# Local attention's bias pass in two rounded parts on row tiles, with VectorE's copy of the turned values moved behind the next pair's maxima

## What was changed

The bias map, with the masks in it, is kept as two tiles of a rounded float type (F32R): the rounded sum, and what the rounding left over. VectorE makes the second part with one more operation on the same PSUM bank. The one-hot keys are copied into two such tiles by ScalarE, one of them negated, and the bias pass is four matmuls of the rounded type (two parts by two images) instead of two of plain float32. The tiles lie in memory that the routed attention uses later. In passes 1 to 13, VectorE's copy of the turned values of pair p + 1 comes after the maxima of pair p + 2 instead of before them.

```diff
-        b_map = arena[:, COLS:2 * COLS].rearrange("p (a n r c) -> p a n r c", a=2, r=BR, c=BC)
-        b_blk = arena[:, COLS:2 * COLS].rearrange("p (a n q) -> p a n q", a=2, q=BR * BC)
+        h_st = sb("h_st", [P, 2, 2, 2, NPOS], F32R)
+        b_st = h_st[:, 0].rearrange("p w a (n q) -> p w a n q", q=BR * BC)
+        b_map = b_st.rearrange("p w a n (r c) -> p w a n r c", c=BC)
+        b_top = h_st.bitcast(F32)[:, 0].rearrange("p w a (n r c) -> p w a n r c", r=BR, c=BC)
+        k_st = h_st[:, 1, 0, :, 0:NKEY].rearrange("p w (r c) -> p w r c", c=KC)
...
-                for h in range(2):
-                    mm = nc.tensor.matmul(ps[:, 2 * xb + h, 0:NKEY], b_blk[C * h:C * h + C, a, blk, :],
-                                          onehot[C * h:C * h + C, :, 0:KC], start=False, stop=True)
+                for part in range(2):
+                    for h in range(2):
+                        mm = nc.tensor.matmul(ps[:, 2 * xb + h, 0:NKEY], b_st[C * h:C * h + C, part, a, blk, :],
+                                              k_st[C * h:C * h + C, part], start=False, stop=(part == 1))
...
-            pe.wait_ge(S["k_loaded"], 32)
+            pe.wait_ge(S["keys_set"], 2)
             pe.wait_ge(S["q_copied"], 1)
-            pe.wait_ge(S["bias_added"], 2)
+            pe.wait_ge(S["bias_added"], 4)
...
                 if p < 3:
-                    pe.wait_ge(S["bias_added"], p + 2)
+                    pe.wait_ge(S["bias_added"], 2 * p + 4)
...
+            act.wait_ge(S["k_loaded"], 32)
+            for part in range(2):
+                nc.scalar.mul(k_st[:, part], onehot[:, :, 0:KC], 1.0 - 2 * part).then_inc(S["keys_set"], 1)
             square(0, 3)
...
+                raw = ps[:, BBANK[2 * a + half], :].rearrange("p (n r c) -> p n r c", r=BR, c=8)
                 nc.vector.tensor_tensor(
-                    b_map[:, a, :, :, cols],
-                    ps[:, BBANK[2 * a + half], :].rearrange("p (n r c) -> p n r c", r=BR, c=8),
+                    b_map[:, 0, a, :, :, cols], raw,
                     masks_xy.rearrange("p (n r c) -> p n r c", n=1, r=BR)[:, :, :, cols]
                     .broadcast_to([P, NBLK, BR, 8]), ALU.add).then_inc(S["bias_added"], 1)
+                dve.wait_ge(S["bias_added"], 4 * a + 2 * half + 1)
+                nc.vector.scalar_tensor_tensor(
+                    b_map[:, 1, a, :, :, cols], b_top[:, 0, a, :, :, cols], -1e29, raw,
+                    ALU.max, ALU.subtract).then_inc(S["bias_added"], 1)
...
             for p in range(1, NPAIR - 2):
                 normalise(p + 1)
-                copy_values(p + 1)
                 if p < 3:
                     add_bias(1, p - 1)
                 maxima(p + 2)
+                copy_values(p + 1)
                 add_mixed(p)
```

More of the change, by code:

```diff
@@ L97, in build @@
         q_blk = arena[:, 0:COLS].rearrange("p (a n q) -> p a n q", a=2, q=BR * BC)
-        b_map = arena[:, COLS:2 * COLS].rearrange("p (a n r c) -> p a n r c", a=2, r=BR, c=BC)
-        b_blk = arena[:, COLS:2 * COLS].rearrange("p (a n q) -> p a n q", a=2, q=BR * BC)
-        v_pad = arena[:, 2 * COLS:2 * COLS + n_v].rearrange("p (a h w) -> p a h w", a=2, w=WP)
+        h_st = sb("h_st", [P, 2, 2, 2, NPOS], F32R)
[3 more added lines that the diff above has]
+        k_st = h_st[:, 1, 0, :, 0:NKEY].rearrange("p w (r c) -> p w r c", c=KC)
+        v_pad = arena[:, COLS:COLS + n_v].rearrange("p (a h w) -> p a h w", a=2, w=WP)
         prt = arena.rearrange("p (a b c q) -> p a b c q", a=2, b=2, c=NKC)
@@ L123, in build @@
         vo_bd = sb("vo_bd", [P, P])
-        h_st = sb("h_st", [P, 2, 2, 2, NPOS], F32R)
         g_st = sb("g_st", [P, 2, 2, NPOS], F32R)
@@ L140, in build @@
         names = """x0_loaded x1_loaded eye_loaded w_loaded c_loaded m_loaded t_loaded mean_loaded s_loaded zeroed w_zeroed eps_set
-            idle_set centre_ready centred centre_copied squared var_ready std_ready normed wk_turned wk_copied tab_ready tab_copied masks_set pads_set k_loaded q_ready q_copied
+            idle_set centre_ready centred centre_copied squared var_ready std_ready normed wk_turned wk_copied tab_ready tab_copied masks_set pads_set k_loaded keys_set q_ready q_copied
             v_ready v_copied bias_ready bias_added v_staged scores_ready
```

## The program it belongs to

```python
def local_attention(x, wq, wk, wv, rel_x, rel_y):      # x: (4, 64, 32, 32), normalised over channels
    xp = pad(x, 3)
    q, k, v = wq @ xp, wk @ xp, wv @ xp                # 1x1 projections, 64 channels
    win_q = q[:, :, 3:35, 3:35]                        # the 32 x 32 centre
    bias_x = einsum('bgxhw,xk->bhwk', qx, rel_x)       # 7 values for each position
    bias_y = einsum('bgyhw,yk->bhwk', qy, rel_y)       # 7 values for each position
    logits = einsum('bchw,bchwkl->bhwkl', win_q, patches_7x7(k))
    logits = logits + bias_x[..., None, :] + bias_y[..., :, None]
    attn = softmax(logits over the 49 neighbours)
    return einsum('bhwkl,bchwkl->bchw', attn, patches_7x7(v))

x = x + local_attention(ln(x), ...)
t = tokens(x)
t = t + routed_steps(ln(t), ...)   # 33 steps; each picks weights by an argmax, then attention and/or MLP
return from_tokens(t)
```

## Where the time went without the edit

| what | us |
|---|---|
| median of 3 runs (lowest to highest) | 245.65 (245.62 to 247.22) |
| the profiled execution | 245.56 |
| its span | 243.4 |
| TensorE busy in the span | 229.4 (94%) |
| VectorE busy in the span | 159.9 (66%) |
| ScalarE busy in the span | 151.0 (62%) |
| TensorE busy, 60 to 80 us | 20.00 of 20.00 |
| bias matmuls (line 452), busy | 11.1, 64 records |
| copy of the turned values (line 1086), busy | 8.8, 16 times |
| adding the masks to the bias (line 1052), busy | 2.8, 4 times |

### Its profile

The page is one execution under the profiler, slowest core; times in us unless marked ns, Lnnn a source line. Parts: engine busy times, 40 slices in busy tenths (PEclk is TensorE's granted clock), DMA queues, the critical chain, the costliest instruction groups (busy, mean ns, idle before and its releaser), DMA issues.

```text
span 243.4 us, 5399 instructions
## 1 busy us (share of the span) xinstructions
PE 229.4 (94%) x2001; PEld 155.4 (64%) x2002; DVE 159.9 (66%) x300; ACT 151.0 (62%) x291; POOL 25.5 (10%) x37
## 2 busy tenths in 40 slices
PE   7979989999999999999999999999999999998991
PEld 3348567656777655422476777887888888885330
DVE  1155646677866626844669999897778778762642
ACT  2653643564566693544659989879887766782641
POOL 9600231121222000520000000000000000000000
PEclk9999999999999999999999999999999999999998
DMA  6600000000000000000100000000000000000016
GB/s 152 135 0 3 3 3 1 4 0 3 1 0 3 0 19 18 1 0 13 34 0 3 0 0 4 1 3 0 3 0 3 0 3 0 3 0 4 1 26 147
DMA packets 3151, 3.60 MB, mean 15 GB/s; under 512 B 1077, under 2 KB 2229, under 8 KB 3126
## 3 DMA queue, kind: packets, MB, share of 16 engines
q1 hardware_dynamic: 2486, 2.59, 4.7%
q10 hardware_dynamic: 544, 0.66, 1.1%
q0 software_dynamic: 96, 0.00, 0.0%
HBM read 2.21 MB, written 1.05 MB: 13 GB/s over the span
## 4 chain that ended last, share of the span: by engine, by line
PE 79%; ACT 8%; DVE 7%; issue 4%; DVEq 1%; ACTq 1%
PE ps L656 12%; PE ps L642 11%; PE ps L621 11%; PE ps L709 6%; PE ps L723 6%; PE ps L485 5%; PE ps L473 4%; PE ps L448 4%; PE ps L452 3%; PE ps L362 3%; PE ps L406 2%; DVE sq L1025 2%; ACT prob L820 2%; PE ps L332 2%; PE ps L462 1%
## 5 line engine op out<-in xcount | busy, mean ns | idle before, releaser
L942 ACT COPY arena<-ps 128x1024 f32<-128x1024 f32 x32 | 32.3, 1010 | 15.8 <-PE ps L642 15.6
L621 PE MATMUL ps<-h_st,g_st 128*128 128x512 f32 x128 | 38.6, 423 | 0.7 <-ACT late L890 0.4
L1173 DVE TENSOR_REDUCE negmax<-ps 128x1 f32<-128x1024 f32 x32 | 38.4, 1218 | 1.3 <-PE ps L621 0.9
L890 ACT ACTIVATE late<-ps,negmax 128x1024 f32<-128x1024 f32 x32 | 35.8, 1120 | 5.0 <-DVE negmax L1173 4.5
L642 PE MATMUL ps<-eye,late 128*128 128x128 f32 x256 | 33.5, 274 | 0.6 <-DVE late L1183 0.2
L642 PEld LDWEIGHTS ps<-eye,late 128*128 128x128 f32 x256 | 29.1, 141 | 6.9 <-DVE late L1183 2.7
L820 ACT ACTIVATE prob<-ps,negmax 128x308 f32<-128x308 f32 x32 | 16.3, 514 | 27.7 <-DVE negmax L1068 27.7
L656 PE MATMUL ps<-arena,late 128*64 128x128 f32 x512 | 31.5, 276 | 1.1 <-ACT arena L942 1.1
L656 PEld LDWEIGHTS ps<-arena,late 128*64 128x64 f32 x512 | 27.6, 137 | 3.9 <-issue 2.2
L621 PEld LDWEIGHTS ps<-h_st,g_st 128*128 128x128 f32 x128 | 21.7, 188 | 8.8 <-issue 3.2
L1183 DVE TENSOR_SCALAR late<-late,rinv 128x1024 f32<-128x1024 f32 x32 | 24.1, 753 | 1.1
(11 more groups left out here) (120 smaller groups left out, 322.4 us busy)
## 6 DMA issues: line engine op xcount, KB each, us to landing
out<-osum SPq DMA_DIRECT2D x8, 128.0 KB, 2.4
x<-in_x SPq DMA_DIRECT2D x2, 256.0 KB, 5.1
x<-in_x ACTq DMA_DIRECT2D x2, 256.0 KB, 5.3
onehot<-in_key_onehot SPq DMA_DIRECT2D x2, 133.0 KB, 2.7
w1d<-in_ffn_w SPq DMA_DIRECT2D x4, 64.0 KB, 2.4
w2p<-in_ffn_pack SPq DMA_DIRECT2D x2, 65.5 KB, 2.3
spread_w<-in_spread_mat SPq DMA_DIRECT2D x4, 32.0 KB, 5.4
mean_w<-in_mean_mat SPq DMA_DIRECT2D x1, 96.0 KB, 2.2
```

The source lines that it names most:

```text
L621: mm = nc.tensor.matmul(ps[:, 2 * h + c, :], g_st[:, b2, h, q0:q0 + P], h_st[:, b2, h, part, c * 512:c * 512 + 512], start=(part == 0), st ...
L890: nc.scalar.activation(pr[:, n % 2, :], ps[:, 2 * (n % 2):2 * (n % 2) + 2, :], ACT.Exp, bias=negmax[:, 0, n % 2:n % 2 + 1], accum_out=rows ...
L942: nc.scalar.copy(prt[:, n // 8 % 2, n % 2, :, q0:q0 + P], ps[:, bank:bank + 2, :].rearrange("p b (c q) -> p (b c) q", c=4)).then_inc(S["s_ ...
L1173: nc.vector.tensor_reduce(negmax[:, 0, n % 2:n % 2 + 1], ps[:, 2 * (n % 2):2 * (n % 2) + 2, :], mybir.AxisListType.XY, ALU.max, negate=Tru ...
```

## A guess before measuring

TensorE was taken to bound the pairs of local attention, with a VectorE loop of the same length beside it. The terms -3.0 - 0.8 + 0.75 + 0.7 gave about -2.3 us, so 243.3 us, range 241.6 to 245.4.

## Measured

About level: a run takes 0.29% less time than it did.

The changed kernel took 244.98 us (median of 20 runs, 244.35 to 246.27) against 245.82 us for the kernel before (20 runs, 245.21 to 247.22). The ratio is 0.9971, with a 95% interval of 0.9957 to 0.9985: faster by about 0.3%, where 2.3 us, about 0.9%, had been forecast.

What follows compares the result with a forecast made beforehand.

Steps and rivals of the forecast that it cites:

- The sign: Whole kernel: forecast about 2.3 us faster; chances 0.46 faster by over 1%, 0.48 within 1%, 0.06 slower by over 1%.
- two loops of about the same length: Late pairs of local attention: TensorE bounds them at 3.22 us, and a loop of maxima, exponentials, normalising and copy runs beside it.
- VectorE's loop falls to about 2.76 us, so TensorE stays the limit: Late pairs after the change: VectorE's loop takes about 2.76 us, and TensorE limits each pair near 2.95 us.
- Either half alone: Late pairs: the rounded bias pass or the moved copy by itself would leave them to the other loop.
- The rounded bias pass: Scores on TensorE: four rounded matmuls take 0.36 us instead of 0.63 us, 0.27 us less for each pair.
- the rival in which the matmuls of the two images do not overlap: Bias pass on TensorE: four steps take 0.72 us, nothing is won, 246.9 us; no chance of its own given.
- eleven passes: Passes 3 to 13 of local attention: the shorter bias pass gives 3.0 us in all.
- The second bias part in passes 1 and 2: TensorE waits for VectorE's 0.69 us operation before the mix, since the bank is shared; counted as 0.35 us each.
- The first pairs: Start of local attention: second bias part delays the first scores by 0.75 us; shorter scores of three pairs save 0.8 us.

## Review

### Why the forecast gain was too large: the moved copy brought VectorE into GpSimd's way

The change made the kernel faster by 0.3% (ratio 0.9971, interval 0.9957 to 0.9985), and the prediction had forecast 0.9%, 243.3 us instead of the measured 244.98 us. The sign was right, and so was the idea that two loops of about the same length, TensorE's and VectorE's, both had to get shorter. The length of VectorE's loop after the change was not.

**The main cause.** Moving the copy lets VectorE reach its normalising earlier in each pair, into the very time when GpSimd stages values (copies those of a later pair into the tile that TensorE turns). In the trace after, GpSimd's staging starts at 74.24 us for 0.70 us, and VectorE's normalising at 74.31 us. It then takes 1.10 us, where it took 0.67 to 0.71 us in most late pairs before (late pairs are the seven between the mixes of pairs 6 and 13). This stretch of 0.4 us sits in the loop of maxima, exponentials and normalising, from which the move had just taken the 0.46 us of the copy. The loop fell to 3.18 us, not to 2.76 us, and six of the seven late pairs came down from about 3.23 to 3.18 us only. With the staging held back until the normalising is done, and everything else as in the change, a late pair took 3.00 us and the kernel 244.18 us; with the staging cut to one row in fourteen, again 3.00 us a pair and 244.36 us (with all of the change it was 244.98 us). Over the seven late pairs that is 1.05 us of the gain that the overlap had eaten.

**The step that failed: "VectorE's loop falls to about 2.76 us, so TensorE stays the limit".** The 2.76 us are the 3.22 us of a late pair less the 0.46 us by which the copy held back the maxima; every other duration of the loop was left as it was. So the normalising stayed at 0.67 to 0.71 us, although the trace before already showed the same two instructions at about 1.0 us in the earlier passes, where GpSimd's staging stood over them:

```profile
49.20 0.71 POOL L313 TENSOR_TENSOR v_st<-arena,ones_c 128x308 f32<-128x308 f32 x1 [3.42 <-PE ps L462]
49.37 0.99 DVE L1077 TENSOR_SCALAR prob<-prob,rinv 128x308 f32<-128x308 f32 x2
```

In those passes TensorE is the limit and the stretch costs nothing: from the mix of pair 2 to that of pair 6 the changed kernel takes 15.58 us, and the same with the staging held back. In the late pairs before, GpSimd was two thirds through when VectorE began (74.48 us for 0.70 us against 74.95 us), and the shift that was forecast, 0.46 us, is as long as that distance of 0.47 us.

**The two loops: right.** Either half alone was said to leave the late pairs to the other loop. With the copy put back ahead of the maxima and the rounded bias pass kept, the seven late pairs took 22.62 us, the same as before, with TensorE idle ahead of the mixes, and the kernel 246.22 us. With the copy moved and the plain bias pass kept, they took 22.80 us, and the kernel 245.93 us. Neither is faster than before; together they are.

**The rounded bias pass: nearly right.** The forecast was 0.27 us less for each pair. The scores of a pair fell from 1.26 to 1.01 us on TensorE, and the rival in which the matmuls of the two images do not overlap did not come about. In the passes that TensorE bounds, 3 to 6, a pair fell from 4.11 to 3.89 us; without the overlap a late pair fell from 3.23 to 3.00 us. At 0.22 to 0.23 us, not 0.27, eleven passes lose about 0.5 us of the forecast 3.0. (For that rival the prediction gave 246.9 us; its own terms without the gain, 0.75 + 0.7 us on top of 245.65, give 247.1.)

**The second bias part in passes 1 and 2: the size right, one reason not.** The forecast was 0.35 us each. The two passes grew from 10.38 to 11.10 us together, and the mix waits 0.53 us for this VectorE instruction in each. One reason given was that the copy no longer stands ahead of it; with the copy put back the two passes took 11.11 us, so its place makes no difference here.

**The first pairs: mis-sized.** The forecast set 0.75 us for the second part against 0.8 us from the shorter scores of three pairs. The way from TensorE's first matmul on the input to the first mix grew from 25.14 to 25.44 us. The first part of this was right: the first scores start 0.72 us later after that matmul (23.56 - 7.19 against 23.03 - 7.38 us), waiting for the second part. The saving was not: TensorE has 1.33 us of idle time before the first mix, waiting for ScalarE's copy of the projected values (1.11 us before), so what the later scores save runs into that wait.

**The sum by the traces.** From the first input matmul on: start +0.30 (forecast -0.05), passes 1 and 2 +0.72 (+0.7), passes 3 to 6 -0.88 and late pairs -0.53 (together -3.0), and from the mix of pair 13 to that of pair 14 -0.29, which the forecast did not count and which the copy moved alone gives as well (3.22 to 2.93 us). That is -0.68 us; the spans of the two profiled executions differ by 0.8 us, of which 0.19 us is an earlier start of that first matmul. The medians differ by 0.84 us. Without the overlap, the late pairs give -1.58 us in place of -0.53.

The Trainium skill's page "SBUF — State Buffer", section "Who interferes with whom", says that VectorE shares one of its port pairs with GpSimd, that a tensor_scalar can use that pair, and that whoever issues first holds it for a whole instruction while the other blocks. The traces agree in the main, though no run shows the ports themselves. A narrower window shows the first of the two normalising instructions by itself, and it alone carries the stretch:

```profile
74.31 0.81 DVE L1087 TENSOR_SCALAR prob<-prob,rinv 128x308 f32<-128x308 f32 x1
```

It took 0.81 us, against a mean of 0.38 us in the late pairs before, so a little over half of it was spent waiting. The second of the two took 0.37 us, from 75.04 us on, and was not slowed. The first ended at 75.12 us, 0.18 us after the record of GpSimd's instruction (74.94 us). Had VectorE been blocked to the end of that record, an instruction of 0.37 us would have ended about 0.2 us later (an estimate); why it did not stays open.

### What to carry to other kernels

When a change takes an instruction out of a loop, ask what the instructions that move up will now run beside; the trace before often has another stage where they do, with the price beside it. A stretched instruction that costs nothing in one stage, since another engine bounds it, is a warning for the stage where its own engine becomes the limit. And where two loops have about the same length, cutting only one gives nothing, and cutting both gives only as much as the shorter of the two cuts, each loop measured as it will run after the change.

### What the runs showed of the hardware

Where GpSimd's staging had started first, the price of the overlap for VectorE's two normalising instructions was close to the part of GpSimd's instruction that was left, less about 0.2 us. With 0.63 us left when VectorE began, the normalising took 0.43 us longer; with 0.54 us (passes 3 to 6 before) 0.32 us; with 0.23 us (74.95 against 75.18 us in the kernel before) 0.04 us; with 0.14 us (one row staged) nothing. GpSimd's own 0.70 us did not change when it was first. When VectorE had started first (40.22 against 40.37 us in the kernel after), GpSimd took 0.79 us and VectorE 1.12 us: 0.38 us for its first instruction and 0.82 us for the second, which began behind GpSimd's start. VectorE's maxima, which read PSUM, took 0.80 us with GpSimd beside them, and 0.79 us alone.
